# A token loop whose 75-node frames are cut as 64 and 11 nodes instead of by 64-node chunks across frames

### What is the reference?

```python
def _layer(x, A, W, b, g, be, m, v, relu):
    x = jnp.einsum('btvc,co->btvo', x, W)
    x = jnp.einsum('uv,btvo->btuo', A, x)      # mixes the 75 nodes of a frame
    x = x + b
    x = (x - m) * (g * jax.lax.rsqrt(v + EPS)) + be
    if relu:
        x = jax.nn.relu(x)
    return x
x = _layer(x, A, W0, b0, g0, be0, m0, v0, relu=True)      # 3 -> 128
x = _layer(x, A, W1, b1, g1, be1, m1, v1, relu=True)      # 128 -> 128
x = _layer(x, A, W2, b2, g2, be2, m2, v2, relu=False)     # 128 -> 64
return x.mean(axis=2)
```

### What was edited?

A frame is now cut in 64 nodes and 11 nodes. The 64 of each of the 5 frames make one chunk (75 columns, two quarters side by side). The 11s of the 5 frames of a quarter, 55 rows, are cut in two shares of 22 + 6 and 22 + 5 rows; the shares of the four quarters stand in one tile of 128 rows, and four 32-row matmuls of 225 columns mix them, one for each quarter. Layer 0 is done two groups ahead. Layer 1 is in float16 parts for one quarter and in float32 for three. GpSimd adds the 75 nodes as three times 25 in two instructions over 20 frames each, of which two quarters come from this group and two from the one before; VectorE sums 25 nodes of 20 frames in one instruction. The set-up stores the inputs in the new order with three ScalarE instructions in place of one.

```diff
-        for t in range(CHUNKS):
-            f0, w = SPAN[t]
-            for y, a in ((y0hi, AThi), (y0hi, ATlo), (y0lo, AThi)):
-                for j in range(2):
-                    rows = slice(HALF * j, HALF * j + HALF)
-                    last = nc.tensor.matmul(ps[:, Z1B + 2 * p + j, f0 * V:f0 * V + w],
-                                            y[rows, par, p, t * C:(t + 1) * C], a[rows, BAND0[t]:BAND0[t] + w],
...
+        def main(p, f):
+            call, t = divmod(f + 1, 3)
+            for n, (y, a) in enumerate(parts(call, p * HC + t * C)):
+                for i in range(2):
+                    rows = slice(HALF * i, HALF * i + HALF)
+                    last = nc.tensor.matmul(ps[:, Z1B + 2 * p + i, f * V:(f + 1) * V], y[rows], a[rows, 0:V],
...
+        def rest(half):
+            c0, o0 = V + half * RESTW, REST_F0[half] * V
+            for y, a in parts(0, half * HC):
+                for q in range(QUART):
+                    rows = slice(TAIL * q, TAIL * q + TAIL)
+                    nc.tensor.matmul(ps[:, Z1B + q, o0:o0 + RESTW], y[rows], a[rows, c0:c0 + RESTW],
+                                     start=False, stop=False, skip_group_check=True, tile_position=(TAIL * q, 0))
...
+    def body(it, par, pair):            # TensorE
+        mix(it, par)
+        if more(it):
+            layer0(it + AHEAD, par, 0, pair + 3 - par)
+        if late(it, 1):
+            layer1(2, z1late[:, 1 - par, 0, :])
+        layer1_split(it)
+        pe.wait_ge(z1f_done, it * 3 + 1)
+        layer1(1, z1f[:])
+        if more(it):
+            layer0(it + AHEAD, par, 1, pair + 3 - par)
+        if late(it, 1):
...
+            layer1(3, z1late[:, 1 - par, 1, :])
...
-        nc.gpsimd.tensor_tensor(y[:, :, U1:2 * U1], y[:, :, U1:2 * U1], y[:, :, 0:U1], ALU.add).then_inc(halved, 1)
+        nc.gpsimd.tensor_tensor(y1[:, par, s0:s1, U:2 * U], y1[:, par, s0:s1, U:2 * U], y1[:, par, s0:s1, 0:U],
+                                ALU.add).then_inc(third_added, 1)
...
+        nc.gpsimd.tensor_tensor(y1[:, par, s0:s1, U:2 * U], y1[:, par, s0:s1, U:2 * U], y1[:, par, s0:s1, 2 * U:V],
+                                ALU.add).then_inc(added, 1)
...
+    def body(it, par, pair):            # VectorE
+        z1_low(it)
+        if more(it):
+            y0_low(it + AHEAD, par, 0)
...
+            weigh(it - 1, par, 2)
+        weigh(it, par, 0)
+        weigh(it, par, 1)
+        if more(it):
+            y0_low(it + AHEAD, par, 1)
+        if late(it, 1):
+            weigh(it - 1, par, 3)
+            pool_nodes(it - 1, 1 - par)
```

More of the change, by code:

```diff
@@ L55 @@
 FW = FR * D
[L59 to L66, removed]
-def band_pieces():
-    out = []
-    for t in range(CHUNKS):
[L73 to L78, removed]
+MAIN = HALF
+REST = V - MAIN
+TAIL = P // QUART
+ZMAIN = GF * P
+ZREST = QUART * HALF
+ZW = 2 * ZMAIN + ZREST
+ZHALF = ZMAIN + P
+RESTW = 3 * V
+REST_F0 = (0, GF - 3)
+BANDW = V + 2 * RESTW
+MID = GF // 2
+SHARE = (REST + 1) // 2
+def band_pieces():
+    out = [(MAIN * i, 0, 0, MAIN) for i in range(2)]
+    for half in range(2):
+        first = REST_F0[half]
+        rows = [(n * REST, f, MAIN, REST) for n, f in enumerate(f for f in range(first, first + 3) if f != MID)]
+        rows.append((2 * REST, MID, MAIN + half * SHARE, REST - SHARE if half else SHARE))
+        for r, f, v, n in rows:
+            out += [(TAIL * q + r, V + half * RESTW + (f - first) * V, v, n) for q in range(QUART)]
     return out
 def build(nc, x_v, txt, AT, A, W0T, W1, W2, par01, par1, par2, weights, out):
-    zs = nc.dram_tensor("z_rows", [GROUPS, 2, 2, CIN, PAIRS * HC], F16, kind="Internal").ap()
+    zs = nc.dram_tensor("z_rows", [GROUPS, 2, CIN, ZW], F16, kind="Internal").ap()
     h2_dram = nc.dram_tensor("h2_rows", [B * S, D], F32, kind="Internal").ap()
@@ L130, in build @@
         zst_loaded = [sem(f"z_static_loaded{i}") for i in range(2)]
-        with nc.sbuf_tensor("zp", [P, ZK, 2, 2, PAIRS * HC], F16) as zp:
+        with nc.sbuf_tensor("zp", [P, ZK, 2, ZW], F16) as zp:
             setup(nc, ps, x_v, AT, A, W0T, W1, W2, par01, par1, par2, zs, zp, zst, z_stored, zst_loaded,
@@ L143, in fetch @@
 def fetch(eng, zs, zst, zst_loaded, it, par):
-    src = zs[bass.ds(it, 1)].rearrange("one h w c e -> h (one w c) e")
+    src = zs[bass.ds(it, 1)].rearrange("one w c e -> one (w c) e")
     for half in range(2):
         eng.dma_start(zst[HALF * half:HALF * half + 4 * CIN, par],
-                      src[half].rearrange("(one r) e -> one r e", one=1).to_broadcast([2, 2 * CIN, PAIRS * HC])
+                      src[:, :, ZHALF * half:ZHALF * half + ZHALF].to_broadcast([2, 2 * CIN, ZHALF])
                       ).then_inc(zst_loaded[par], 16)
@@ L227, in band_half @@
             eng.wait_ge(band_clear, 1)
-            for t, f, r, v, n in pieces:
-                c0 = BAND0[t] + (f - SPAN[t][0]) * V
-                eng.dma_start(band[HALF * half + r:HALF * half + r + n, c0:c0 + V], AT[v:v + n, :]).then_inc(band_loaded[half], 16)
+            for row, c0, v, n in pieces[half::2]:
+                eng.dma_start(band[row:row + n, c0:c0 + V], AT[v:v + n, :]).then_inc(band_loaded[half], 16)
         def whole(k):
-            return zf[0:ZP, k].rearrange("p h r t i e -> p h (r t i e)")
+            return zf[0:ZP, k, :]
         def high(k):
-            return zp[0:ZP, k, :, 0]
+            return zp[0:ZP, k, 0, :]
         def low(k):
-            return zp[0:ZP, k, :, 1]
+            return zp[0:ZP, k, 1, :]
         with nc.Block() as block:
@@ L283, in z_whole @@
                     k, q = divmod(n, QUART)
-                    nc.scalar.activation(zf[0:ZP, k, :, q // 2, :, q % 2, :],
-                                         ps[0:ZP, n % BANKS, 0:GP].rearrange("p (h t e) -> p h t e", h=2, e=HALF),
-                                         ACT.Identity).then_inc(zf_done, 1)
+                    z = ps[0:ZP, n % BANKS, 0:GV].rearrange("p (f v) -> p f v", v=V)
+                    p, i = divmod(q, 2)
+                    m0 = p * (ZMAIN + ZREST)
+                    rest = zf[0:ZP, k, ZMAIN:ZMAIN + ZREST].rearrange("p (h q e) -> p h q e", h=2, q=QUART)[:, :, q, :]
+                    nc.scalar.activation(zf[0:ZP, k, m0:m0 + ZMAIN].rearrange("p (f i e) -> p f i e", f=GF, i=2)[:, :, i, :],
+                                         z[:, :, 0:MAIN], ACT.Identity)
+                    ends = ps[0:ZP, n % BANKS, 0:2 * RESTW].rearrange("p (h f v) -> p h f v", h=2, v=V)[:, :, 0:2, MAIN:V]
+                    nc.scalar.activation(rest[:, :, 0:2 * REST].rearrange("p h (f e) -> p h f e", f=2), ends, ACT.Identity)
+                    mid = ps[0:ZP, n % BANKS, MID * V + MAIN:MID * V + MAIN + 2 * SHARE]
+                    last = nc.scalar.activation(rest[:, :, 2 * REST:2 * REST + SHARE], mid.rearrange("p (h e) -> p h e", h=2), ACT.Identity)
+                    last.then_inc(zf_done, 1)
                 def roots():
@@ L296, in z_high @@
                     act.wait_ge(zf_done, (k + 1) * QUART)
+                    if k == 0:
+                        act.wait_ge(pad_clear, 1)
                     nc.scalar.activation(high(k), whole(k), ACT.Identity,
@@ L358, in x_max @@
                                      apply_absolute_value=True).then_inc(x_reduced, 1)
-                v_.memset(ps[:, 0:BANKS, GV:GP], 0.0).then_inc(pad_clear, 1)
+                for k in range(ZK):
+                    last = v_.memset(zf[:, k, ZMAIN:ZMAIN + ZREST].rearrange("p (q e) -> p q e", e=TAIL)[:, :, 2 * REST + SHARE:TAIL], 0.0)
+                last.then_inc(pad_clear, 1)
                 link(v_.memset(mx[:], 0.0))
@@ L506, in sem @@
             return ctx.enter_context(nc.semaphore(name))
[L508 to L514, removed]
+        y0hi = sb("y0hi", [P, 2, 2, 2 * HC], F16)
+        y0lo = sb("y0lo", [P, 2, 2, 2 * HC], F16)
+        y0f = sb("y0_whole", [P, 2, HC])
+        z1hi = sb("z1hi", [P, GV], F16)
+        z1lo = sb("z1lo", [P, GV], F16)
+        z1f = sb("z1_whole", [P, GV])
+        z1late = sb("z1_whole_late", [P, 2, 2, GV])
+        y1 = sb("y1", [P, 2, QUART * GF, V])
         y0_ready = sem("y0_ready")
@@ L522, in tokenise @@
         z1hi_done = sem("z1hi_done")
-        z1lo_done = [sem("z1lo_by_dve"), sem("z1lo_by_pool")]
+        z1lo_done = sem("z1lo_done")
         z1f_done = sem("z1_whole_done")
[L525 to L528, removed]
+        y1_ready = [sem(f"y1_ready{u}") for u in range(QUART)]
+        y1_done = [sem(f"y1_done{u}") for u in range(QUART)]
+        third_added = sem("third_added")
+        added = sem("added")
+        pooled = sem("pooled")
         Y0B, Z1B = 0, 2
-        Y1B = ((5, 4), (6, 7))
+        Y1B = (2, 3, 6, 7)
         LAST = GROUPS - 1
-        U1 = V // 2
+        AHEAD = 2
+        U = V // 3
         def steps(eng, body):
@@ L542, in steps, with more, slots @@
             body(LAST - 1, 1, LAST // 2 - 1)
-            body(LAST, 0, LAST // 2 - 1, last=True)
+            body(LAST, 0, LAST // 2 - 1)
```

(176 more changed lines are left out.)

121 lines of the change are left out of this document (26 added, 95 removed).

### Where does the old version spend its time?

One profiled execution on the slowest core, in us unless ns is written; L12 is line 12 of the kernel. 1 busy time (PEld: TensorE's weight loads), 2 busy tenths in 40 slices (PEclk: granted clock), 3 DMA queues, 4 the chain that ended last, 5 costly groups with the idle time before them and its releaser, 6 DMA issues. The chain is left out here.

```text
span 1548.8 us, 63953 instructions
## 1 busy us (share of the span) xinstructions
PE 1488.9 (96%) x22603; PEld 1157.1 (75%) x22603; DVE 1392.2 (90%) x3311; ACT 1224.3 (79%) x2912; POOL 1332.9 (86%) x1309
## 2 busy tenths in 40 slices
PE   7499999999999999999999999999895999999998
PEld 7477777777777777777777777777784888888887
DVE  6389999999999999999999999999878999999998
ACT  3388888888888888888888888888345777877776
POOL 2289999999999999999999999999677888888887
PEclk9999999999999999999999999999986999999999
DMA  5300000000000000000000000001020000000001
GB/s 118 101 9 8 8 7 7 7 8 8 8 8 7 7 8 8 8 8 7 7 8 8 8 8 7 7 7 26 9 54 22 0 0 0 0 0 0 0 0 41
DMA packets 21671, 21.68 MB, mean 14 GB/s; under 512 B 12254, under 2 KB 19342, under 8 KB 21271
## 3 DMA queue, kind: packets, MB, share of 16 engines
q1 hardware_dynamic: 19482, 19.28, 4.7%
q0 software_dynamic: 1120, 1.44, 0.4%
q10 hardware_dynamic: 1044, 0.64, 0.2%
HBM read 14.43 MB, written 6.92 MB: 14 GB/s over the span
## 5 line engine op out<-in xcount | busy, mean ns | idle before, releaser
L727 DVE SCALAR_TENSOR_TENSOR y<-ps,negb,abar 128x375 f32<-128x375 f32 x820 | 459.0, 601 | 20.9 <-PE ps L622 2.1
L600 PE MATMUL ps<-AThi,y0hi 64*128 64x150 f16 (+1 forms) x4920 | 446.0, 218 | 4.1 <-POOL y0lo L678 3.9
L600 PE MATMUL ps<-ATlo,y0hi 64*128 64x150 f16 (+1 forms) x4920 | 446.1, 214 | 0.0
L600 PE MATMUL ps<-AThi,y0lo 64*128 64x150 f16 (+1 forms) x4920 | 445.8, 215 | 0.0
L678 POOL TENSOR_TENSOR y0lo<-y_whole,y0hi 128x384 f16<-128x384 f32 x410 | 375.8, 917 | 43.1 <-issue 14.9
L692 POOL TENSOR_TENSOR y<-y 128x370 f32<-128x370 f32 x410 | 400.9, 978 | 0.9 <-DVE y L727 0.8
L1307 POOL TENSOR_TENSOR rs<-var,expo 128x8 f32<-128x8 f32 x180 | 313.5, 1753 | 54.1 <-DVE var L1374 54.1
L648 ACT ACTIVATE y0hi<-ps 128x384 f16<-128x384 f32 x410 | 217.8, 531 | 149.5 <-PE ps L582 145.0
L622 PE MATMUL ps<-z_whole,W1s 128*128 128x375 f32 x820 | 313.6, 504 | 0.0
L657 ACT ACTIVATE z_whole<-ps 128x375 f32<-128x375 f32 x615 | 293.2, 535 | 0.8 <-PE ps L600 0.7
L734 DVE TENSOR_REDUCE pooledT<-y 128x380 f32 (+1 forms) x410 | 223.1, 545 | 51.7 <-POOL y L692 51.4
(11 more groups left out here) (190 smaller groups left out, 2476.4 us busy)
## 6 DMA issues: line engine op xcount, KB each, us to landing
z_static<-z_rows SPq DMA_DIRECT2D x410, 18.0 KB
xs<-in_x_v SPq DMA_DIRECT2D x5, 720.7 KB, 9.5
z_rows<-zp SPq DMA_DIRECT2D x10, 240.0 KB
h_rows<-h SPq DMA_DIRECT2D x16, 96.0 KB, 1.8
h2r<-h_rows SPq DMA_DIRECT2D x6, 256.0 KB, 2.6
out<-h2r SPq DMA_DIRECT2D x6, 256.0 KB, 2.3
z_rows<-zp POOLq DMA_DIRECT2D x5, 240.0 KB, 3.0
h<-in_txt SPq DMA_DIRECT2D x1, 512.0 KB, 4.7
```

Source lines behind the costliest of these rows:

```text
L600: last = nc.tensor.matmul(ps[:, Z1B + 2 * p + j, f0 * V:f0 * V + w], y[rows, par, p, t * C:(t + 1) * C], a[rows, BAND0[t]:BAND0[t] + w], s ...
L727: nc.vector.scalar_tensor_tensor(y1[:, par, 2 * p + i].rearrange("p f v -> p (f v)"), ps[:, Y1B[p][i], 0:GV], negb1[:, 0:1], abar[:].rearr ...
```

### How long did it take before?

| | before |
|---|---|
| time, median of 3 | 1547.59 us (1546.23 to 1549.14) |
| span of the profiled execution | 1548.8 us |
| TensorE busy (matmul) | 1488.9 us, 96% |
| VectorE busy | 1392.2 us, 90% |
| GpSimd busy | 1332.9 us, 86% |
| ScalarE busy | 1224.3 us, 79% |
| 600 to 1100 us: TensorE, VectorE, GpSimd, ScalarE busy | 494.8, 462.2, 462.2, 421.7 us |
| granted clock from 100 to 1100 us | 1.00 |

### Faster or slower?

The kernel now needs 3.0% more time.

The changed kernel takes 1594.73 us (median of 4 runs, 1593.74 to 1595.07) against 1548.32 us before (median of 4): ratio 1.0298, 95% interval 1.0284 to 1.0313. It is 46.4 us slower; 1506 us, faster, had been forecast. The profiled execution has a span of 1592.8 us.

A forecast was written before the change was run, and what follows sets the result against it. TensorE's queue was taken to bound the token loop, VectorE and GpSimd close behind. A period of 4.72 us, 0.22 less, saves 45 us over 205 groups; about 4 us return: 1506 us, 1475 to 1535 in 8 of 10 cases.

The forecast's parts named there:

- a sum of the columns that TensorE streams: TensorE's queue in the token loop: mixing saves about 0.35 us, layer 1 returns some; net 0.1 to 0.2 us a group less.
- The mixing was to fall by 0.35 us: Mixing on TensorE: about 2.0 us a group before; after, 1.05 us of narrow pairs plus 0.6 us of 32-row steps.
- Layer 1 was to give back: Layer 1 on TensorE: one quarter swaps three float16 passes, 0.48 us, for float32, estimated at 0.63 to 0.75 us.
- Layer 0 two groups ahead: TensorE's token loop: removes the wait for ScalarE's evictions, counted as 0.05 to 0.1 us.
- The other engines were to follow: VectorE: one sum of about 0.67 us replaces two of 0.545; GpSimd: four instructions, near 4.5 us a group.
- The longer start of the loop: Two groups of layer 0 first, with the extra set-up instructions: returns about 4 us.
- The slower way that was named: 32-row matmuls take turns: six steps cost about 2.25 us, kernel ends near 1850 us; slower in all given 0.12.

### Why was the prediction wrong?

It said 1506 us, a period of 4.72 us instead of 4.94, from a sum of the columns that TensorE streams. The kernel took 1594.7 us, 5.18 us a group. The step that failed is that sum, said to come out at 0.1 to 0.2 us a group less on TensorE: it put the change from matmuls of one row count to those of another at nothing, and TensorE's queue grew by 0.24 us a group.

The main cause is that the change makes TensorE alternate between matmuls of 64, 32 and 128 rows: six changes of the row count a group instead of two, each with about 0.1 us in which no column streams. With the same matmuls in an order that has two more changes (the 32-row steps done in two visits instead of one) the kernel took 1640.4 us, 45.6 us or 0.22 us a group more. With four changes fewer (and one float32 matmul fewer that follows 64 rows), two by moving a call of layer 0 to other 64-row matmuls and two by running the same columns of the 32-row steps at 64 rows (which mixes the 11 nodes with the wrong quarters), the kernel fell from 1594.7 to 1541.0 us, 53.7 us less and below the 1548 of before. The loss was 46.4 us. These 53.7 us also hold waits that came and went with the order, told below. The Trainium skill says in "TensorEngine Tiling (Array Packing)", section "Key Properties", that changing the tiling mode, not just the tile, drains TensorE. The traces agree: 0.08 to 0.11 us at each change, and nothing of the kind between tiles of the same row count.

Point by point:

- The mixing was to fall by 0.35 us if the four 32-row matmuls run side by side. They do, a step of four takes 0.098 us, and the columns take the 1.65 us that were forecast (with 0.035 us for a narrow pair; the 0.04 beside it is rounded). The term lacked the change to 32 rows and back, 0.19 us; the mixing measured 1.84 us, 0.28 less than the 2.12 of the kernel before.
- Layer 1 was to give back 0.15 to 0.27 us (0.63 to 0.75 for 0.48). It gave back 0.39, from 2.42 to 2.81 us of start-to-start time. A float32 matmul streams for 0.64 us, as the estimate said, but each of the three stands next to a 64-row stage: the one ahead of layer 0 takes 0.73 us, the one behind layer 0 0.76 (with a short wait for the low part in it), and the one between layer 0 and the mixing 0.83. With float16 passes of the same columns in place of all float32 (which leaves layer 1 of three quarters out) the kernel was only 14.5 us faster. There the stretch of 0.83 us fell to 0.74, which is the first pass of float32 after 64 rows; the one of 0.76 stayed, as the wait for the low part took what was freed. Of the 0.39 us, 0.16 are columns (0.64 for 0.48, the low end of the estimate); the rest is one more long first pass after 64 rows (0.10), one more change ahead of 64 rows (0.09) and the short wait.
- Layer 0 two groups ahead was to take the wait for ScalarE out of the way, worth 0.05 to 0.1 us. In the rows of the kernel before no matmul stands still for ScalarE; what went away is a gap of 0.09 us inside the mixing, behind VectorE's weighings. The two calls grew from 0.44 to 0.53 us, since each is now followed by a matmul of 128 rows.
- The other engines were to follow, with a sum of 500 elements near 0.67 us and adds near 1.32. They measured 0.66, 1.27 and 1.11 us; the engines have more idle time than before. This held.
- The longer start of the loop was to return about 4 us. It did not: the first mixing starts at 72.3 us of the span, and at 72.7 before.
- The slower way that was named, 32-row matmuls that take turns, did not happen. The change of the row count was not among the rivals, though the kernel before already showed it: layer 0 took 0.26 us to the next matmul when that had 128 rows and 0.18 when it had 64.

What the forecast also missed is a second bound close behind: it counted how busy the other engines are, and not the order in which they serve TensorE. With a call of layer 0 moved into the mixing or ahead of it (two changes fewer), TensorE's own stretch became up to 0.31 us shorter, but the kernel gained only 11 or 23 us, by where the call was put: once a wait of 0.24 us for VectorE's low part appeared, once a gap of 0.16 us before banks that VectorE was still reading. In all six runs the time came out above what the changes of the row count alone would make, by 2 to 36 us: the gaps have the price that was counted, and the waits that closed in behind them were not counted. Even with two changes a group the period was 4.92 us, and its trace still has a wait of about 0.25 us for the low part, which VectorE starts 0.30 us after ScalarE has the high part done, as other work of VectorE comes first. That another order of the evictions would bring the 4.72 us is only argued; it was not tried.

### What carries over to other kernels?

Count the changes of a matmul's row count in one period and price each from the trace (here 0.1 us, more than a 75-column pair at 0.035) before packing leftovers in smaller tiles or interleaving stages; keep matmuls of one row count together. An idle weight queue is not an idle TensorE: put the start of the next matmul against the columns of the one before, before a wait is blamed. Here the weight queue stood idle for 0.46 us a group ahead of the float16 passes, and with those passes put later, where what they need was long ready, the kernel took 8.5 us more, not less. When one stretch of a loop gets shorter, look at the ring of evictions that closes behind it; moving a layer-0 call into the mixing gave back 0.31 us a group on TensorE here, of which the kernel kept 0.05.

### What did the hardware show?

Four 32-row matmuls of 225 columns side by side take 0.098 us from start to start, the same as two 64-row ones (five steps in 0.49 us, 602.41 to 602.90 in the changed kernel, and 604.13 to 604.62 with the same columns done at 64 rows), so packing the leftovers itself works as hoped; a visit of six such steps, 0.59 us, pays 0.19 us for getting there and back. While the row count stays, the next weights load about one step ahead of their matmul (602.81 for the step at 602.90); at each of the six changes of the group the load and the first matmul start together, within 0.01 us (both at 603.10 behind the 32-row steps). A float32 matmul of 128 rows takes 0.10 us more in its first pass after 64-row matmuls (0.583 against 0.479 us, in the changed kernel), and nothing more after 128-row float16 ones.
